# Moving one feed-forward sum and splitting a slot's scores by unit in a two-layer cross-attention kernel

### What does this kernel compute?

```python
# layer 0: 20 heads of 64; context is (8, 256, 96)
x = cross_attention(ln1(x), ln1(x), wq1, wk1, wv1, wo1, bo1) + x    # "self"
x = cross_attention(ln2(x), context, wq2, wk2, wv2, wo2, bo2) + x   # "cross"
h = ln3(x) @ w_ff1 + b_ff1
a, gate = h[..., :640], h[..., 640:]
x = (a * gelu(gate)) @ w_ff2 + b_ff2 + x                            # "ff", "y2"

# layer 1: 8 heads of 20; residual = x
enc, ca = context[:, :252], context[:, 252:]
hs = mha(x @ Wq, enc @ Wk, enc @ Wv)                                # "enc"
ca_q1 = einsum('btc,th->bch', ca, Wq_ca)[:, indices, :]             # 96 different rows
ca_hs1 = mha(ca_q1, residual, residual)                             # "ca"
ca_hs2 = mha(ca_hs1 @ Wq, ca @ Wk_ca, ca @ Wv_ca)
out = (hs + ca_hs2) @ Wout + b_out + residual
```

### What was edited?

It has two parts. In the third `enc` slot of the last period the two fills change places: `y2-1` (batch 6's feed-forward sum, 20 matmuls) goes first, into `pa`, and `q2_0+0` (batch 7's first cross queries, 8 matmuls) second, into `pb`. In the slots behind the last cross attention (two `ca` and four `enc` slots of batch 6, as many of batch 7) the scores of the first unit are all made before those of the second; each unit waits only until the unit that used its bank is through its exponentials, and reports as soon as its own last matmul is done.

```diff
--- before.py
+++ after.py
@@ -102,7 +102,7 @@
     ("self", 0, ["qk2+0 v2p-2", "qk3+0 v1+0 outres-2 sum2-1 var2-1", "qk4+0 blocks-2 rows2-1", "qk5+0 ln2T-1 res2-1", "qk6+0 v2+0 low2-1",
                  "qk7+0 v3+0", "qk8+0 ff0-1", "qk9+0 ff1-1", "v4+0 ff2-1", "ctx+0 ff3-1"]),
     ("ca", -2, ["q2T-2 ff4-1", "k2_0+0 v2_0+0 sum1+0 var1+0"]),
-    ("enc", -2, ["k2_1+0 v2_1+0 rows1+0", "ln1T+0 v2_2+0 res1+0", "q2_0+0 y2-1 low1+0", "cq1T-1 x3T-1"]),
+    ("enc", -2, ["k2_1+0 v2_1+0 rows1+0", "ln1T+0 v2_2+0 res1+0", "y2-1 q2_0+0 low1+0", "cq1T-1 x3T-1"]),
     ("cross", 0, ["q2_1+0 v2_3+0", "q2_2+0 keyT-1", "k2_2+0 cq2-2", "q2_3+0 s2-2 s2exp-2", "k2_3+0 v2_4+0 s2norm-2", "q2_4+0 p2T-2",
                   "k2_4+0 c2T-2", "c2w-2 v2p-1", "final-2 q2T-1", "blocks-1 - outres-1"]),
     ("ca", -1, ["- -", "- - sum2+0 var2+0"]),
@@ -181,6 +181,10 @@
 BANK_OF = {f: bank for bank in FILLS for f in FILLS[bank]}
 
 FF_SLOT = {FF_ORDER.index((int(name[2]), b)): i for i, slot in enumerate(SLOTS) for _, name, b in slot.fills if name[:2] == "ff"}
+
+
+
+LIGHT = max(i for i, slot in enumerate(SLOTS) if slot.kind == "cross")
 
 
 def ff_after(i, slots_later):
@@ -1017,10 +1021,10 @@
                     last = pe.matmul(out_ap, l, r, start=(n == 0), stop=(n == 2))
                 return last
 
-            def scores(i):
+            def scores(i, apart):
 
                 kind, b, h = UNITS[i]
-                wait_pos(pe, "exp_done", i)
+                wait_pos(pe, "exp_done", i - 1 if apart else i)
                 k = unit_keys(kind)
                 if kind == "self":
                     wait_taken(pe, f"qk{h // 2}", b)
@@ -1048,6 +1052,17 @@
                 both = (halves(h), halves(h + 1))
                 parts = len(both[0])
                 last = [None, None]
+                if apart:
+
+                    for u in range(2):
+                        wait_pos(pe, "exp_done", i - 1 + u)
+                        qs, ks = both[u][0]
+                        for t in range(TT):
+                            q, keys = (qs[:, t, :], ks[:, t, :]) if kind == "ca" else (qs[:, t * P:(t + 1) * P], ks)
+                            last[u] = pe.matmul(s_bank[u][0:CTX if kind == "ca" else P, t * TOK:t * TOK + k], q, keys,
+                                                start=True, stop=True)
+                        last[u].then_inc(sems["scores_ready"], 1)
+                    return
                 for t in range(TT):
                     for n in range(parts):
                         for u in range(2):
@@ -1272,7 +1287,7 @@
 
             for i, slot in enumerate(SLOTS):
                 if slot.units:
-                    scores(slot.units[0])
+                    scores(slot.units[0], i > LIGHT)
                 ended = ends_group(i - 2)
                 if ended is not None:
                     values(ended)
```

### Where does the old version spend its time?

One profiled execution on the slowest core, in us unless ns is written; L12 is line 12 of the kernel. 1 busy time (PEld: TensorE's weight loads), 2 busy tenths in 40 slices (PEclk: granted clock), 3 DMA queues, 4 the chain that ended last, 5 costly groups with the idle time before them and its releaser, 6 DMA issues.

```text
span 1122.6 us, 25842 instructions
## 1 busy us (share of the span) xinstructions
PE 1070.6 (95%) x9264; PEld 876.2 (78%) x9264; DVE 708.3 (63%) x1798; ACT 809.4 (72%) x2561; POOL 507.1 (45%) x553
## 2 busy tenths in 40 slices
PE   5999999999999899999999999999999999899877
PEld 4777888888778787888878888888878888778665
DVE  7767766666765566656676566765666566554642
ACT  6777877876776577867778677876788667676644
POOL 2344544544553344535455354544545354433523
PEclk9999999999999999999999999999999999899897
DMA  9301000000000000000000000000000000000000
GB/s 258 87 1 43 1 2 5 1 2 7 5 1 8 7 1 5 1 7 8 1 6 2 13 2 5 2 1 13 1 5 1 7 2 1 1 2 7 1 1 13
DMA packets 13556, 15.14 MB, mean 13 GB/s; under 512 B 3252, under 2 KB 11192, under 8 KB 13432
## 3 DMA queue, kind: packets, MB, share of 16 engines
q1 hardware_dynamic: 12776, 11.19, 3.7%
q10 hardware_dynamic: 656, 2.31, 0.6%
HBM read 12.18 MB, written 1.31 MB: 12 GB/s over the span
## 4 chain that ended last, share of the span: by engine, by line
PE 76%; ACT 11%; DVE 7%; issue 5%; DMA 0%; POOL 0%; ACTq 0%; DVEq 0%
PE o_bank L1112 14%; PE s_bank L1057 14%; PE t_bank L1073 13%; PE pa L1009 10%; PE y_bank L1130 6%; ACT prob L555 6%; PE pb L1009 5%; ACT pT L570 3%; DVE nmax L732 3%; PE pa L1017 3%; PE pb L1198 2%; PE pb L1017 2%; ACT qk_hi L582 1%; PE pa L1210 1%; DVE qk_lo L801 1%
## 5 line engine op out<-in xcount | busy, mean ns | idle before, releaser
L469 POOL TENSOR_TENSOR prob<-prob,rinv 128x512 f32<-128x512 f32 (+2 forms) x416 | 425.1, 1043 | 581.7 <-DVE rinv L740 581.7
L555 ACT ACTIVATE prob<-s_bank,nmax 128x256 f32<-128x256 f32 (+2 forms) x832 | 382.2, 471 | 232.2 <-DVE nmax L732 231.5
L732 DVE TENSOR_REDUCE nmax<-s_bank 128x2 f32<-128x512 f32 (+2 forms) x416 | 267.3, 684 | 168.7 <-PE s_bank L1057 167.7
L570 ACT ACTIVATE pT<-t_bank 128x512 f32<-128x512 f32 (+1 forms) x416 | 224.1, 601 | 32.7 <-PE t_bank L1073 31.7
L1073 PE MATMUL t_bank<-ident,prob 128*128 128x128 f32 (+2 forms) x1664 | 216.8, 274 | 0.0
L1073 PEld LDWEIGHTS t_bank<-ident,prob 128*128 128x128 f32 (+2 forms) x1664 | 187.0, 142 | 6.8 <-issue 4.0
L1112 PE MATMUL o_bank<-pT,val_buf 128*64 128x256 f32 x1280 | 173.4, 392 | 7.8 <-ACT pT L570 7.5
L555 ACT ACTIVATION_READ_ACCUMULATOR prob<-s_bank,nmax 128x1 f32 (+1 forms) x832 | 168.7, 203 | 0.0
L801 DVE TENSOR_TENSOR qk_lo<-pa,qk_hi 128x512 fp32r<-128x512 f32 x149 | 102.9, 690 | 47.9 <-ACT qk_hi L582 47.8
L740 DVE RECIPROCAL rinv<-rsum 128x2 f32<-128x2 f32 (+1 forms) x416 | 64.9, 162 | 104.3 <-ACT prob L555 102.2
L1112 PEld LDWEIGHTS o_bank<-pT,val_buf 128*64 128x64 f32 x1280 | 77.6, 136 | 59.1 <-ACT pT L570 15.9
(11 more groups left out here) (231 smaller groups left out, 1837.3 us busy)
## 6 DMA issues: line engine op xcount, KB each, us to landing
wo<-in_w_o SPq DMA_DIRECT2D x2, 800.0 KB, 12.6
xs<-in_x SPq DMA_DIRECT2D x8, 160.0 KB, 2.4
second_buf<-in_w_main ACTq DMA_DIRECT2D x2, 640.0 KB, 4.4
out<-o_sb SPq DMA_DIRECT2D x8, 160.0 KB, 1.9
second_buf<-in_w_ctx SPq DMA_DIRECT2D x1, 960.0 KB, 12.0
second_buf<-in_w_rem ACTq DMA_DIRECT2D x2, 480.0 KB, 5.5
ctx_in<-in_ctx SPq DMA_DIRECT2D x8, 96.0 KB, 2.1
wf<-in_w_f SPq DMA_DIRECT2D x1, 400.0 KB
```

The lines of the kernel that those rows point to most:

```text
L469: pool.tensor_tensor(p, p, r, ALU.mult).then_inc(sems["norm_ready"], 1)
L555: last = act.activation(prob[0:min(q, P), i % RING, t * k:t * k + k], s_bank[i % 2][0:min(q, P), t * TOK:t * TOK + k], ACT.Exp, bias=nmax[ ...
L570: act.activation(pT[:, i % RINGT, :, 0:width], src, ACT.Copy).then_inc(sems["pT_ready"], 1)
L732: dve.tensor_reduce(nmax[0:q, i % RINGT, :], s_bank[i % 2][0:q, :].rearrange("p (t k) -> p t k", t=2)[:, :, 0:k], AX.X, ALU.max, negate=Tr ...
```

### How long did it take before?

| | us |
|---|---|
| median of 3 runs | 1129.38 |
| lowest, highest | 1126.37, 1129.53 |
| the profiled execution's own time | 1124.48 |
| its span in the trace | 1122.6 |
| TensorE busy (matmul) | 1070.6 (95%) |
| ScalarE busy | 809.4 (72%) |
| VectorE busy | 708.3 (63%) |
| GpSimd busy | 507.1 (45%) |
| chain that ended last | PE 76%, ACT 11%, DVE 7%, issue 5% |

### What did the forecast say?

The prediction took TensorE to set the pace where the change acts. From 1129.4 us it took 4.5 for the sum and a net 4 for the split, giving 1121 us, range 1115 to 1127.

### What happened to the run time?

Run time stayed within half a per cent, down by 0.33%.

| | before | changed |
|---|---|---|
| median, us (17 runs each) | 1127.49 | 1123.14 |
| lowest to highest, us | 1123.34 to 1131.54 | 1119.48 to 1128.63 |
| ratio, 95% interval | | 0.9967 (0.9952 to 0.9982) |

The kernel became faster by 0.33%, about 3.7 us by the ratio; the two medians are 4.35 us apart. The forecast was 8.4 us.

A forecast was written before the change was run, and what follows sets the result against it.

The forecast's parts named there:

- The sum in the wait: Feed-forward sum put ahead of the cross queries fills TensorE's 2.25 us wait: about 5 us saved, 4.5 counted.
- without the wait the clock should not fall: At the feed-forward sum and cross queries: ordinary speed, 2.75 us and 1.15 us, so the pair ends near 977.5.
- The cost of the split: Twelve slots of scores: eight matmuls take about 1.72 us against 1.1, some 0.6 us more a slot, 7 in all.
- The gain of the split: Same twelve slots: first unit waits for one exponential step instead of two, half of 1.56 us; TensorE's idle gaps shrink.
- The two smaller terms: The last token attention loses 2 to 3 us; around the last feed-forward the split wins about 2 us.
- The clock at the end: With the last gap, 1.36 us, closed, the last 15 us shrink by some 7 us; chance two in three.

### Why the forecast had the direction right and the size wrong

The measured outcome has one main cause: batch 6's feed-forward sum now runs while TensorE would stand idle for batch 7's normalised input. With that swap alone the kernel took 0.9968 of its time before (0.9943 to 0.9993), with both parts 0.9967 (0.9952 to 0.9982), and with the split of the scores alone 1.0008 (0.9991 to 1.0025).

That the measured 1123.1 us comes within some 2 us of the forecast 1121 is in part luck. The forecast started from three runs of the kernel before with a median of 1129.4 us; 17 runs have 1127.5. Of the 8.4 us that it promised, 3.7 came.

- **The sum in the wait: right, and the amount nearly.** I had counted 4.5 us: the 2.25 us wait, plus the queries and the sum at full clock. In the traces with the swap alone and with both parts the stretch from batch 5's first encoder scores to batch 7's first cross scores shrank from 24.0 to 20.3 us, 3.7 us; in the run with both parts and eight idle matmuls near the end, where the clock held in this stretch, to 18.8, 5.2 us. The step that was off is "without the wait the clock should not fall": in the changed kernel it fell all the same, well ahead of the sum (the values at 973 us take 1.51 us instead of 0.87, the sum starts at 978.5), behind two shorter waits of 0.82 and 0.61 us (granted clock 0.78 and 0.87 in the two 5 us stretches from 970 us; before, 1.00 and 0.50). Why it fell there stays open: before, waits of 0.82 and 0.61 us stood at the same place and the clock held behind them until 975 us. When the old order was kept and the wait filled with idle work, the low clock also moved ahead, and the stretch took 22.7 us: so by that one trace some 2.4 us of the 3.7 come from the work done in the wait and the other 1.3 from the clock. The time of that kernel, 0.9997 of before (0.9980 to 1.0015), does not resolve the 1.3.
- **The cost of the split: wrong.** I had charged 0.6 us of TensorE time to each of twelve slots, 7 us, because matmuls of one unit behind those of the other would no longer overlap. Where both units may start, a slot's eight matmul passes took 1.11 to 1.12 us before and 1.11 to 1.14 after, at full clock: the engine runs the two units side by side in either order. The Trainium skill, "TensorEngine Tiling (Array Packing)", section "Key Properties", says that different tiles of the array can run matmuls in parallel; this trace agrees, and shows it also where the program issues one unit's passes all behind the other's: four of one unit alone took 1.08 us. Only where the second unit has to wait does the first run alone.
- **The gain of the split: that same overlap takes it back.** The scores waited 2.3 us less in all for exponentials. But at the place with the largest wait it shrank by 0.81 us (2.19 to 1.38) while the scores, now one unit behind the other, took 0.81 us longer (2.05 to 2.86, with the split alone): nothing was left. I had priced the shorter wait and the longer matmuls as separate things; they are the same time spent in another way. The two smaller terms came to little as well. With the split alone batch 7's token attention took 7.59 us instead of 7.64, where I had forecast 2 to 3 us of loss; from batch 6's token attention to batch 7's feed-forward sum it was 38.97 us instead of 39.09, where about 2 us were to be won.
- **The clock at the end: wrong, and the largest missing term.** I gave two chances in three that the last 15 us would return to full speed, some 7 us, once the gap ahead of the last scores closed. It did not close, 1.36 us became 0.54, and the granted clock there was 0.57 as before (0.55). My own figure said as much: half of the 1.56 us of exponentials, 0.78, taken from 1.36 leaves 0.58. That a low clock made the end slow is borne out: with eight matmuls that nobody reads added in the last slots of the changed kernel, the clock was 1.00 there in the profiled execution, the stretch from the last scores to the end took 14.6 us instead of 18.7, and the kernel 0.9921 of the time before (0.9890 to 0.9953). So about 4 to 5 us were to be had from the clock, not 7, and the split did not collect them. The Trainium skill, "TensorE: Matmul & The Clock Gate", section "What's actually happening", says that the throttled clock is the default and activity lifts it; the stretch at 1.00 with eight matmuls more agrees, though with these eight and 27 others the clock at the end was 0.88.

What stays open: which of the eight matmuls kept the clock up (they stand in four places, and only two of them fill the last gap), how often they do, and whether they would do the same without the split; none of this was tried.

### What carries over to other kernels?

Look in the timeline of the busiest engine for a wait with ready work right behind it in program order, and move that work ahead: here this was worth 3.7 us, and nothing else in the change showed a gain. A shorter wait is no gain if it is bought by starting alone what used to run in pairs; take the start of the next instruction on the same engine, not the wait, as the measure. When a forecast has a term for a clock that recovers, ask whether the gap closes or only shrinks, since half a gap gave nothing back here.

### What did the runs show of the hardware?

Eight matmul passes of two units on different rows of the array took about as long as four passes of one unit that ran alone at full clock. The lines are of the changed kernel, from TensorE's timeline: batch 6's first token attention slot, and then the last slot with scores, in a view that ends at 1105.70 us, ahead of the second unit's passes (granted clock 0.98 from 1104.96 to 1106.00):

```profile
1038.84 1.11 PE L1062 MATMUL s_bank<-second_buf,cq1T 20*96 20x256 f32 x8
```

```profile
1104.96 1.08 PE L1062 MATMUL s_bank<-k2T,second_buf 20*128 20x252 f32 x4 [0.54 <-ACT prob L559]
```

And a TensorE that is busy is not thereby at full speed: in the last stretch of the changed kernel it was busy 15.15 of 16.00 us at a granted clock of 0.57, while 10.75 of 12.00 us with the added matmuls went with 1.00. The busy time is itself longer at the low clock: the values behind the last scores took 1.93 us there and 1.07 with the added matmuls.
